# A transformer layer pair in one kernel: batch loop written out, a PSUM bank given back after the first of three copies, and mixed products in front of value products

### What is the reference?

```python
def _L0_ffn_ref(x, ...):
    x = x + mla_attention(rmsnorm(x, norm1_w), Wq, Wdkv, Wuk, Wuv, Wo, ln_g, ln_b)   # 16 heads of 8, RoPE on q and k, causal
    x = x + moe(rmsnorm(x, norm2_w), gate_w, gate_b, W1, b1, W2, b2)                 # argmax of 4 experts
    return x

x = x + 0.5 * _L0_ffn_ref(_layernorm(x), ...)
x = x + _L0_attn_ref(_layernorm(x), ...)      # scores = q k + q_rope k_rope, causal softmax, values, W_o
x = x + 0.5 * _L0_ffn_ref(_layernorm(x), ...)
```

### Which lines change?

The loop over pairs of batches is replaced by a Python loop over all steps, so every step is written out and its waits are against constants. ScalarE increments `q_taken`/`k_taken`, which hands the bank on, behind the first copy; the half copies read `rot1` instead of the bank, after a wait for that first copy, and increment a new semaphore `q_turned`/`k_turned`, which GpSimd waits for. In each slot TensorE issues the mixed products ahead of the value products and the third maximum chunk.

```diff
@@ semaphore names of a1 and a3
-        FFN_ONLY = ("y_ready y_saved q_taken q_cos q_sin k_taken k_cos k_sin ...
+        FFN_ONLY = ("y_ready y_saved q_taken q_turned q_cos q_sin k_taken k_turned k_cos k_sin ...
@@ attention_steps
             start = s["first"] + s["first_at"] // SLOTS + s["ahead"]
-            full = s["first"] + s["last_at"] // SLOTS, s["first"] + B + s["first_at"] // SLOTS
-            full = full[0] + (full[1] - full[0]) % 2, full[1]
+            stop = s["first"] + B + s["last_at"] // SLOTS
             begin(eng, s)
-            for t in range(start, full[0]):
-                step(t, t % 2)
-            with eng.Fori(0, (full[1] - full[0]) // 2) as i:
-                for n in range(2):
-                    step(2 * i + (full[0] + n), (full[0] + n) % 2)
-            stop = s["first"] + B + s["last_at"] // SLOTS
-            for t in range(full[1], stop):
+            for t in range(start, stop):
                 if after is None or t < stop - AHEAD:
                     step(t, t % 2)
                     continue
@@ GpSimd, rotation of q and k
-                                pool.wait_ge(s[name + "_taken"], now[0] + 1)
+                                pool.wait_ge(s[name + "_turned"], now[0] + 1)
                                 pool.tensor_tensor(rot1[:, :], rot1[:, :], const("fcos"), ALU.mult).then_inc(s[name + "_cos"], 1)
...
-                                pool.wait_ge(s[name + "_taken"], now[0] + 1)
+                                pool.wait_ge(s[name + "_turned"], now[0] + 1)
                                 pool.tensor_tensor(rot2[:, :], rot2[:, :], const("fsin"), ALU.mult).then_inc(s[name + "_sin"], 1)
@@ ScalarE, q and k of a1 and a3
-                    act.activation(rot1[:, :], ps_mix[:, :], ACT.Copy)
-
                     half = P // 2
-                    act.activation(rot2[0:half, :], ps_mix[half:P, :], ACT.Copy)
-                    act.activation(rot2[half:P, :], ps_mix[0:half, :], ACT.Copy).then_inc(s[use + "_taken"], 1)
+                    act.activation(rot1[:, :], ps_mix[:, :], ACT.Copy).then_inc(s[use + "_taken"], 1)
+                    act.wait_ge(s[use + "_taken"], b + 1)
+                    act.activation(rot2[0:half, :], rot1[half:P, :], ACT.Copy)
+                    act.activation(rot2[half:P, :], rot1[0:half, :], ACT.Copy).then_inc(s[use + "_turned"], 1)
@@ TensorE, one slot
                     maxima(1, 2)
+                    for n, (at, use) in enumerate(s["mix"]):
+                        if now := due(s, t, par, slot, at):
+                            mix(use, *now, use_before(t, par, n))
                     for quad in range(QUADS):
                         for piece in range(3):
                             if now := due(s, t, par, slot, CHUNKS * quad + PV_SLOT[piece]):
                                 pv(*now, quad, piece)
                     maxima(2, 3)
-                    for n, (at, use) in enumerate(s["mix"]):
-                        if now := due(s, t, par, slot, at):
-                            mix(use, *now, use_before(t, par, n))
                     maxima(3, None)
```

More of the change, by code:

```diff
@@ L349, in macaron_program @@
                   "o_ready o_taken resid_in stored ln_link ln_root ")
-        FFN_ONLY = ("y_ready y_saved q_taken q_cos q_sin k_taken k_cos k_sin lat_ready lat_taken lat_link lat_root lat_normed "
+        FFN_ONLY = ("y_ready y_saved q_taken q_turned q_cos q_sin k_taken k_turned k_cos k_sin lat_ready lat_taken lat_link lat_root lat_normed "
                     "lT_ready lT_taken half_in halved route_link route_root n2_ready n2T_ready n2T_taken lg_ready choose_link "
```

### Where does the old version spend its time?

The page is one execution under the profiler, slowest core; times in us unless marked ns, Lnnn a source line. Parts: engine busy times, 40 slices in busy tenths (PEclk is TensorE's granted clock), DMA queues, the critical chain, the costliest instruction groups (busy, mean ns, idle before and its releaser), DMA issues. The chain is left out here.

```text
span 2903.1 us, 65588 instructions
## 1 busy us (share of the span) xinstructions
PE 2405.7 (83%) x18143; PEld 1312.9 (45%) x18207; DVE 1816.1 (63%) x7878; ACT 1676.1 (58%) x2766; POOL 1762.0 (61%) x2114
## 2 busy tenths in 40 slices
PE   1689887888985957999999999958998898899498
PEld 0244444344444843444444545523444344444287
DVE  3678776777852226666666666547786787787122
ACT  1267776676762433655555555535776676677344
POOL 6578877797643454444434443366887797784344
PEclk9999999999997977999999999968999999999699
DMA  2233423342414847565555555223333343332276
GB/s 71 68 90 80 101 64 83 81 93 72 94 36 155 246 123 149 106 128 113 125 115 118 118 112 119 55 51 88 79 85 89 74 92 74 78 84 59 90 235 187
DMA packets 229141, 296.12 MB, mean 102 GB/s; under 512 B 25220, under 2 KB 193611, under 8 KB 219632
## 3 DMA queue, kind: packets, MB, share of 16 engines
q1 hardware_dynamic: 217024, 264.45, 39.2%
q0 software_dynamic: 11392, 27.36, 2.8%
q10 hardware_dynamic: 432, 0.92, 0.1%
HBM read 211.03 MB, written 83.97 MB: 102 GB/s over the span
## 5 line engine op out<-in xcount | busy, mean ns | idle before, releaser
L1427 DVE CUSTOM_DVE_ANT_0 masked<-ps_max,con 128x512 bf16<-128x512 f32 (+3 forms) x3072 | 1396.5, 487 | 588.3 <-PE ps_max L1159 494.2
L829 ACT ACTIVATE probs<-ps_scores 128x1024 f32<-128x1024 f32 x960 | 973.3, 1020 | 526.0 <-PE ps_scores L1141 260.2
L1159 PE MATMUL ps_max<-kstack,qstack 112*128 112x512 bf16 (+3 forms) x3072 | 792.5, 314 | 149.0 <-DVE mx L1427 129.8
L626 POOL TENSOR_SCALAR_AFFINE_SELECT probs<-probs 128x512 f32<-128x512 f32 x768 | 479.0, 639 | 559.0 <-ACT probs L829 557.5
L1141 PE MATMUL ps_scores<-qstack,kstack 113*128 113x512 bf16 (+3 forms) x3072 | 677.4, 303 | 39.8 <-ACT probs L829 21.7
L1159 PEld LDWEIGHTS ps_max<-kstack,qstack 112*128 112x128 bf16 x3072 | 265.4, 101 | 643.1 <-DVE mx L1427 496.8
L1181 PE MATMUL ps_pv<-probs,vones 128*18 128x512 f32 (+3 forms) x6144 | 544.7, 447 | 5.8 <-POOL probs L626 4.8
L1141 PEld LDWEIGHTS ps_scores<-qstack,kstack 113*128 113x128 bf16 x3072 | 280.3, 98 | 188.1 <-ACT probs L829 50.9
L1427 DVE DVE_READ_ACCUMULATOR2_ANT mx<- 128x1 f32 x3072 | 253.4, 83 | 0.1
L1144 PE MATMUL ps_scores<-qrope,krope 128*128 128x384 bf16 (+3 forms) x960 | 247.7, 295 | 0.0
L1181 PEld LDWEIGHTS ps_pv<-probs,vones 128*18 128x18 f32 x6144 | 124.8, 97 | 240.9 <-issue 207.5
(11 more groups left out here) (158 smaller groups left out, 3026.1 us busy)
## 6 DMA issues: line engine op xcount, KB each, us to landing
probs<-wexp_dram SPq DMA_DIRECT2D x70, 578.0 KB
kstack<-k_dram SPq DMA_DIRECT2D x576, 64.0 KB
q_dram<-qparts SPq DMA_DIRECT2D x48, 384.0 KB, 2.5
k_dram<-kparts SPq DMA_DIRECT2D x48, 384.0 KB, 2.6
qstack<-q_dram SPq DMA_DIRECT2D x96, 192.0 KB
tok<-sorted_dram SPq DMA_DIRECT2D x70, 257.0 KB, 3.2
qstack<-r_dram SPq DMA_DIRECT2D x64, 256.0 KB
kstack<-r_dram SPq DMA_DIRECT2D x64, 256.0 KB
```

The costliest lines, as they stand in the source:

```text
L626: last = pool.affine_select(out=v, in_=v, compare_op=ALU.is_ge, fill=0.0, base=0, pattern=[[0, 4], [1, P]], channel_multiplier=-1)
L829: act.activation(probs[quad % 2][:, piece, :], ps_scores[c % 2][:, :], ACT.Exp, scale=s["scale"])\
L1159: last = pe.matmul(ps[:, k * width:(k + 1) * width], qstack[par][0:s["krows"], h + k, i * P:(i + 1) * P], kstack[par][0:s["krows"], h + k, ...
L1427: last = dve.tensor_tensor_reduce(masked[n % 2][:, k * width:(k + 1) * width], ps_max[n % 2][:, k * width:(k + 1) * width], const("mask")[ ...
```

### How fast was the old version?

| | |
|---|---|
| time, median of 3 runs | 2895.42 us (2893.24 to 2906.18) |
| the profiled execution's own time | 2905.18 us |
| its span | 2903.1 us |
| TensorE matmul busy | 2405.7 us, 83% |
| VectorE busy | 1816.1 us, 63% |
| ScalarE busy | 1676.1 us, 58% |
| GpSimd busy | 1762.0 us, 61% |
| mean granted TensorE clock | 0.939 |
| instructions executed | 65588 |

### Did it help?

Slower: a run takes 3.0% more time than it did.

The changed kernel takes 2983.77 us (median of four runs, 2982.11 to 2989.16) against 2895.88 us (median of four runs of the kernel before): the ratio is 1.030, with a 95% interval of 1.0272 to 1.0328. It is slower by 88 us, where 2779 us was forecast. The profiled execution took 2983.25 us, with a span of 2981.5 us and a granted TensorE clock of 0.958 (0.939 before), so a lower clock is not the cause of the slower kernel.

What follows compares the result with a forecast made beforehand. In the attention stages TensorE and VectorE were taken to hold each other through two score-maximum banks, so either's halt is paid by both. 2895 - 94 (loop returns) - 22 (bank and order, net) = 2779 us, range 2740 to 2835.

Steps and rivals of the forecast that it cites:

- the net of the early bank and the new order: TensorE's mixed-product bank and slot order: earlier bank return, less newly shown waits and later value products, gains 22 us.
- The returns of the loop: Attention loops: 13 returns, 72 us in first and third stage, 22 us in the middle; writing out saves 94 us.
- a refill of the pipeline: After VectorE's halts at loop returns: a refill follows, so their 68.6 us sum is only a floor.
- 9 us for a return: First and third attention stage: one return priced at 10.0 us from a batch pair, taken as 9 us for chance.
- Straight code brings no halts of its own: Written-out attention steps: the trace's straight steps carry no such halt, so little is expected back for the longer program.
- The bank is given back about 1.2 us earlier: Return after the first copy covers TensorE's mean 1.04 us wait for the third, 58.4 us over 56 times.
- The new order only trims this gain: Mixed products before value products show hidden waits on TensorE and delay value products; net with bank 22 us gained.
- the case that was to speak for a slower kernel: Straight code fetched no faster, 94 us stay; mixed products uncover 48 us of waits: 2943 us; chance of slower 0.03.
- one uncovered us per batch: Slower case, TensorE: mixed products in front uncover one us in about one slot per batch, 48 us over 48 batches.

### Why was the prediction wrong?

The main cause of the slower kernel is the order of TensorE's work in a slot. With that order alone put back (value products, third maximum chunk, mixed products), the same kernel takes 2772.7 us instead of 2983.8 us: the order costs 211 us and overruns all that the rest of the change gains. The step of the forecast that failed is the net of the early bank and the new order, put at 22 us gained; the two together cost 174 us (2809.4 us with the loop alone written out, 2983.8 us with all three parts).

The forecast had four steps.

1. The returns of the loop cost 94 us, and writing the steps out gives them back. The size held. With the loop alone written out the kernel took 2809.4 us, 95 us less (ratio 0.967). By stage, fifteen batches of the first and third stage got shorter by 40 and 38 us (72 us were forecast for the two), those of the middle one by 19 us (22 us forecast), so that the sum is closer than its terms, which is luck. In the middle stage only two of the five returns show a halt of VectorE like the one that was priced (4.50 and 4.18 us). VectorE's halts with no releaser, 68.6 us in the kernel before, fell to 2.0 us in the changed kernel.

What follows a halt was read only in part. The forecast spoke of a refill of the pipeline behind it. The trace shows TensorE's granted clock fall to its lower level: around one return of the third stage TensorE is busy 0.28 us in 7.22 us, and in the 6.20 us after that it is busy 6.12 us, at a mean granted clock of 0.52.

```profile
2298.58:2305.80 7.22, 0.28 (x9) 0.19 (x5) 0.75 (x5) 0.00 (x0) 0.23 (x1) 0.70 0.34 59
2305.80:2312.00 6.20, 6.12 (x36) 2.97 (x36) 3.68 (x29) 2.38 (x4) 0.64 (x1) 0.52 0.00 0
```

The columns are the stretch, its length, the busy time of TensorE's matmuls, its weight loads, VectorE, ScalarE and GpSimd, the granted clock, and the DMA share and rate. The sixteen matmuls of a value product took 1.91 us there, 1.06 us at the full clock. The batch with this return in it took 54.21 us (2298.58 to 2352.79) where the others take 44.4 us, and about 3 us of these 9.8 us are thus the clock's. Inside fifteen batches of each attention stage, TensorE was busy 98 us at the lower level before and 35 us with the loop written out; half of the difference, an estimate of 31 us, is the part of the 95 us that came back through the clock. So where the forecast counted 9 us for a return, the halt and the slower matmuls behind it are both in it.

The Trainium skill, "Advanced Engine Details and Errata", section "Control Flow Timing", gives about 51 ns for a branch that is always taken and 108 ns for a compare and branch. No run here times a single branch, but the halt at a return is 7.28 us in the trace, far more than such a branch, and here the measurement decides what a loop costs. Why the engines halt so long there is not shown.

2. Straight code brings no halts of its own. This held: a batch of the third stage between two returns took 44.42 us in the kernel before (from 2254.16 to 2298.58 us) and 44.39 us in the one with only the loop written out (from 2227.83 to 2272.22 us).

3. The bank is given back about 1.2 us earlier, which covers TensorE's wait for the third copy, 58.4 us in all. The mechanism held: with the early bank and the old order 10.0 us of it are left, in the changed kernel 0.7 us. The early return was worth about 31 us of time with the old order, the difference between the ratios 0.967 and 0.957 of the kernels without and with it, and one batch of the third stage went from 44.4 to 42.8 us. With the new order it is worth little: there a batch takes 48.2 us with the late bank and 48.4 us with the early one.

4. The new order only trims this gain, to 22 us net, because it shows some waits that the value products had covered. This step failed, in size and in kind. The order was thereby priced at 58.4 - 22 = 36 us at most, and at 48 us even in the case that was to speak for a slower kernel. It costs 211 us, in two ways that the runs tell apart.

The first way was never priced. The old order was value products, a maximum chunk, mixed product; the new one puts that third chunk behind both long pieces. VectorE masks a chunk in 0.3 to 0.7 us and takes the chunks from two banks, so while TensorE does a mixed product of 0.6 us and value products of 1.05 us in a row, it runs dry. With only this placing (value products, mixed product, chunk) the kernel takes 2915.1 us, 142 us more than with the old order. VectorE's wait for chunks goes from 447.6 us in 880 pieces to 583.7 us in 766 by this. With the old order, then with the third chunk last:

```profile
DVE masked L1420 <- PE ps_max L1152: 447.6, 880, 5.9
```

```profile
DVE masked L1420 <- PE ps_max L1152: 583.7, 766, 5.8
```

TensorE's own wait for the masking goes from 59.1 us to 187.7 us, because the late chunk and the first of the next slot then go out together: in one slot of its third stage two chunks are issued at 2233.60 us, and the next waits 0.65 us for the masking.

The second way was seen but sized too small. With the mixed product in front and the chunk between the two long pieces, the kernel takes 2874.5 us, 102 us more than with the old order, and TensorE waits 67.9 us for the `mT` copy alone (ScalarE's copy of the transposed maxima out of the bank of the mixed products; 0.4 us with the old order). The forecast took one uncovered us per batch. The trace of the changed kernel has, in one batch of the third stage, 1.34 and 0.92 us for `mT` and 0.45 and 0.54 us for `heads` (VectorE's reading of the transposed `av` out of the same bank), 3.3 us; over all 48 batches it is 103.6 / 48 = 2.2 us on the mean. They come because the transposes of `av` stand one slot behind the maxima's transpose in the same bank, and the value products were what filled the time of the copy between them. With only these two transposes put back behind, 80 us return (2904.0 us), although the granted clock falls for a few us in about half of the batches of the first and third stage of that kernel; by the estimate from TensorE's busy time at the lower level, 27 us more would return without that.

The two ways do not quite add: 142 + 102 = 244 us for each by itself, 211 us together. A good part of this gap is the clock. TensorE was busy at the lower level for 42 us with the old order, 54 us with the first way alone, 73 us with the second alone and 35 us with both. Half of each difference taken off, the estimates are 136 + 86 = 222 us against 214 us. In batches at the full clock the same is seen: 46.5 - 42.8 = 3.7 us for the first way, 45.3 - 42.8 = 2.5 us for the second, 48.4 - 42.8 = 5.6 us for both, a tenth less than the sum.

The total of TensorE's busy time would have misled: it is 2370 us (86% of the span) in the fastest kernel of all and 2429 us (84%) in the one with only the third chunk put last, which does the same matmuls and is 142 us slower. The Trainium skill, "Perfetto Trace Analysis", says at its head that matmul busy time is a bad metric for how close a kernel is to the roofline, since matmuls are pipelined. The trace agrees that it is a poor guide: the busy time rose by 59 us without one matmul more. The waits showed where the loss was, the sum of the busy time did not.

What the kernel before had shown beforehand: VectorE waited 494.2 us in 834 pieces for maximum chunks, the largest wait on it by far. A row of that size says that the distance between two chunks in TensorE's list is what a reordering must be priced by.

In the kernel that keeps its loop and gives the bank back late, the same order costs only 166 us (3070.2 us). The 45 us that are missing lie in the first and third stage, where ScalarE's three copies are, and they are there in batches without a return too (3.8 us a batch against 5.6 us). So the traces speak for the bank and not for the loop: part of the new waits falls in the place of the wait for the third copy. No run changes the bank alone under the new order.

What stays open: why an engine halts for several us at the return of the loop, and why the granted clock falls again and again in two of the kernels with a changed order and not in the changed kernel itself.

### What carries over to other kernels?

An in-order engine that feeds another through two buffers is priced by the longest stretch between two of its deliveries, so before moving any piece, write down what stands between the deliveries in the old and the new order. A piece that may wait belongs behind one that never does; what the longer piece covered reappears when the two change places. When a change has three parts, a good price for one (here the loop, 94 us forecast and 95 us measured) says nothing about the other two: price each by itself, and time the cheap reordering alone first. And look at the granted clock batch by batch before two times are compared to within a per cent.

### What did the runs show of the hardware?

- The return of a loop over two batches halted VectorE for 7.28 us on the chain of waits. Writing out the loops with their thirteen returns was worth 95 us: some 9.8 us for each of the eight in the first and third attention stage (40 and 38 us) and 3.8 us for each of the five in the middle one (19 us).
- After 7.22 us in which TensorE was busy for 0.28 us, the next 6.20 us had a mean granted clock of 0.52, and its matmuls took nearly twice as long (1.91 us against 1.06 us).
- With the two transposes put back behind, a batch with a fall of the granted clock to 0.5 in it (mean 0.96) took 47.66 us, and one without (1.00) 46.03 us.
- Written-out code was not slower to run than the looped code in these kernels (44.39 us a batch against 44.42 us), although the instruction queue q8 moved more, as the pages of the kernel before and then of the changed one show (packets, MB, share of the DMA engines):

```profile
q8 instruction: 121, 1.98, 0.3%
```

```profile
q8 instruction: 146, 2.39, 0.3%
```

- A half copy on ScalarE took 0.63 us from SBUF and 0.59 us from the PSUM bank, and waiting for the copy ahead of it added nothing that could be seen. ScalarE's timeline in the changed kernel:

```profile
2303.47 0.60 ACT L847 ACTIVATE rot<-ps_mix 128x512 f32<-128x512 f32 x1
2304.10 0.63 ACT L849 ACTIVATE rot<-rot 64x512 f32<-64x512 f32 x1
2304.74 0.63 ACT L850 ACTIVATE rot<-rot 64x512 f32<-64x512 f32 x1
```
